# A graph layer pair on eight cores: every SBUF tile moved to a multiple of 64 bytes

## The chip, the cores and the metric

The kernel runs on the eight cores of one Trainium2 chip. Each core gets 4 of the 32 batch entries and its own copy of the weights; the cores don't talk to each other. The metric is the device time of the slowest core in microseconds.

## What is computed

Two residual graph layers over `x` (32 x 256 x 512), each on a normalised and rectified input:

```python
h = jnp.maximum(_layernorm(x, axis=-1), 0.0)
x = x + _L0_gnn_ref(h, L0_gnn_wq, L0_gnn_wk, adj, L0_gnn_bm)
h = jnp.maximum(_layernorm(x, axis=-1), 0.0)
x = x + _L1_gnn_ref(h, adj, L1_gnn_W_lang, L1_gnn_W_grav, L1_gnn_W_V, L1_gnn_W_O, ...)
```

The first layer scores all pairs of the 512 nodes (`scores = q[:, None, :] + k[:, :, None]`, a leaky slope, a softmax), gathers `h` with that attention and multiplies by the adjacency. The second makes `z_l` and `z_g` from `h`, the gram matrix of each, one kernel from a cosine and one from a distance (`exp(-d2 / (2 sigma^2))`), masks both with the adjacency, normalises their rows, mixes them, and applies the mix to `h W_V^T W_O^T`.

## The kernel before

Every product is made of two-part operands: a tile X is split into `X_hi` (type fp32r) and `X_lo`, the rest, and `product` (L246 to L251) issues three matmuls for each depth tile: `lhs_lo * rhs_hi`, `lhs_hi * rhs_lo`, `lhs_hi * rhs_hi`. The second operand is the moving one: it streams through TensorE (256, 258 or 512 columns of 4 bytes), while the first, 128 columns wide, is loaded as weights ahead of the matmul (PEld in the profile). In a row of the trace the moving operand stands first behind the arrow: the moving tiles are `ht` in the z products (`bank<-ht_hi,w_lo`), `z_hi` and `z_half` in the y products (L1230, L1231), `wvo`, `att` and `u` in the 512-column ones, `adj_t` in the feature products (258 columns: 256 of the transposed adjacency and two weight columns), and `ident` in every transpose (L1105).

The four batch entries go through a pipeline written out by hand: `TURNS` is 6, and in turn t each engine works on entry t (first layer, "a"), t-1 (second layer up to its kernel matrix, "b") and t-2 (application of that matrix, "k"). The order on each engine is the order of the code. On TensorE (L1197 on) a turn is: features of the next entry, z products with the transposes of the k entry between them, the k product, messages, y products, transposes of y, the mixed products (`mixed_nodes`, moving `wvo`), transposes of the nodes. Semaphores tie the engines: ScalarE rounds a PSUM bank to the `hi` part (`z_hi` L531, `u_hi` L502, `kt_hi` L627), VectorE then makes the `lo` part from the same bank (`low_part`, L243 and L244), and TensorE waits for both. On ScalarE `copy_y` (L555) stands ahead of the rectified messages (`msg` L662), on which VectorE's residual (`x` L1026) waits. At the start of a turn TensorE waits for `u_split[0]`, the `lo` part of the mixed product that VectorE makes at the end of the turn before.

Tiles in SBUF are allocated one behind the other in the order of the `sb` calls (L41); each size is rounded up to 32 bytes per partition. The function `sb` is the whole of what decides where a tile lies.

Of the kernel before, what the change touches and what calls it, by code (L numbers as in the profile page):

```python
# [18 lines left out]
P = 128  # L19
CORES = 8  # L20
F32 = mybir.dt.float32
F32R = mybir.dt.float32r
# [9 lines left out]
def program(nc, x, adj, adj_t, small_in, w_lang_t, w_grav_t, w_fold, out):  # L32


    B, _, CT, D = x.shape
    C = CT * P
# [2 lines left out]

    with ExitStack() as ctx:  # L40
        def sb(name, shape, dt=F32):  # L41
            return ctx.enter_context(nc.sbuf_tensor(name, shape, dt))

        def sem(name):
            return ctx.enter_context(nc.semaphore(name))
# [1 line left out]
        def sems(name, n):  # L47
            return [sem(f"{name}_{k}") for k in range(n)]

        ident = sb("ident", [P, P])  # L50
        ones_col = sb("ones_col", [P, 1])[:]
        minus_half = sb("minus_half", [P, 4])
        adj_off = sb("adj_off", [P, CT, C])
        adj_t_hi = sb("adj_t_hi", [P, CT, C + 2], F32R)
        adj_t_lo = sb("adj_t_lo", [P, CT, C + 2], F32R)
        small = sb("small", [P, 3 * CT + 2])
        wqk = small[:, 0:2 * CT].rearrange("p (t s) -> p t s", t=CT)
        bm_col = small[:, 2 * CT:3 * CT]
# [1512 lines left out]
```

## Time and profile before

| | us |
|---|---|
| time, median of 3 runs (169.23 to 169.91) | 169.32 |
| span of the profiled execution, slowest core | 168.5 |
| spans of all cores | 166.0 to 168.5 |
| PE busy | 161.3 |
| DVE busy | 141.9 |
| ACT busy | 85.5 |

The span is counted from the first to the last instruction of a core; the time holds what lies around it too. PE is TensorE's matmuls, PEld its weight loads, DVE VectorE, ACT ScalarE, POOL GpSimd. A matmul's own duration in a row (277 ns for 256 columns) contains the pipeline's length; what one costs in a row of many is the distance from its start to the next start. "PEclk" is the granted clock of TensorE as a share of its upper level, 2.4 GHz.

### The profile page before, as it was taken

Reading aid. Unit: us, or ns where it says so; the run is one execution under the profiler, and the core shown is the slowest. Engines: PE = TensorE matmul, PEld = TensorE weight load, DVE = VectorE, ACT = ScalarE, POOL = GpSimd, SP = SyncE. Lnnn points to the kernel's source line nnn. Section 1 sums busy time; section 2 is a strip of 40 time slices with the busy share of each in tenths; the row PEclk is TensorE's granted clock in tenths of the full one; section 3 lists DMA queues with packets and bytes.
Section 4 is the critical chain, followed back from the end, with each engine's and each line's share of the span. In section 5 each row is a group of like instructions: output and inputs, shape, how many; then the busy total and the mean of one; then the engine's idle time right before and its main releaser. Section 6 shows DMA issues by size and latency. Waiting matters only on the chain.

```text
span 168.5 us, 2884 instructions; the slowest of 8 cores (166.0 to 168.5 us)
## 1 busy us (share of the span) xinstructions
PE 161.3 (96%) x1081; PEld 146.2 (87%) x1081; DVE 141.9 (84%) x371; ACT 85.5 (51%) x149; POOL 22.3 (13%) x40
## 2 busy tenths in 40 slices
PE   6999999999999999999999999999999999999970
PEld 6998788899989989999889899998898999987660
DVE  0799999699999999999998989979999894159960
ACT  3388829778993525464925135625061546423200
POOL 1303263160030040011000400000004000020000
PEclk9999999999999999999999999999999999999998
DMA  5899501900000030000020000000020000000052
GB/s 125 269 318 282 182 12 24 257 32 6 0 0 4 3 122 0 0 4 2 0 106 22 0 0 0 4 0 0 9 118 4 0 0 4 0 0 0 0 204 49
DMA packets 3325, 9.10 MB, mean 54 GB/s; under 512 B 496, under 2 KB 752, under 8 KB 3312
## 3 DMA queue, kind: packets, MB, share of 16 engines
q1 hardware_dynamic: 3168, 8.91, 17.0%
q8 instruction: 9, 0.15, 0.4%
q14 instruction: 4, 0.03, 0.1%
q10 hardware_dynamic: 144, 0.00, 0.0%
HBM read 6.82 MB, written 2.10 MB: 53 GB/s over the span
## 4 chain that ended last, share of the span: by engine, by line
PE 87%; DVE 8%; issue 1%; POOL 1%; ACT 0%; POOLq 0%; DVEq 0%
PE bank L249 15%; PE bank L251 15%; PE bank L250 15%; PE bank L1105 13%; PE bank L1264 5%; PE bank L1231 5%; PE bank L1230 5%; PE bank L1265 4%; PE bank L1273 4%; PE bank L1288 2%; PE bank L1123 1%; DVE stats L699 1%; PE bank L1132 1%; PE bank L1134 1%; DVE msg L903 1%
## 5 line engine op out<-in xcount | busy, mean ns | idle before, releaser
L249 PE MATMUL bank<-ht_hi,w_lo 128*128 128x256 f32 x120 | 33.9, 282 | 0.0
L251 PE MATMUL bank<-ht_hi,w_hi 128*128 128x256 f32 x120 | 33.3, 277 | 0.0
L250 PE MATMUL bank<-ht_lo,w_hi 128*128 128x256 f32 x120 | 33.3, 277 | 0.0
L249 PEld LDWEIGHTS bank<-ht_hi,w_lo 128*128 128x128 f32 x120 | 22.6, 189 | 0.1
L250 PEld LDWEIGHTS bank<-ht_lo,w_hi 128*128 128x128 f32 x120 | 22.5, 188 | 0.1
L251 PEld LDWEIGHTS bank<-ht_hi,w_hi 128*128 128x128 f32 x120 | 22.5, 188 | 0.0
L531 ACT ACTIVATE z_hi<-bank 128x512 fp32r<-128x512 f32 x16 | 9.4, 589 | 12.0 <-PE bank L251 12.0
L1231 PE MATMUL bank<-z_half,z_hi 128*128 128x256 f32 x64 | 15.5, 283 | 0.0
L1230 PE MATMUL bank<-z_hi,z_lo 128*128 128x256 f32 x64 | 15.5, 283 | 0.0
L391 POOL TENSOR_TENSOR rstd<-var,minus_half 128x2 f32<-128x2 f32 x7 | 5.8, 822 | 62.2 <-DVE var L1038 61.9
L244 DVE TENSOR_TENSOR z_lo<-bank,z_hi 128x512 fp32r<-128x512 f32 x16 | 11.0, 685 | 3.2 <-ACT z_hi L531 2.9
L249 PE MATMUL bank<-wvo_hi,ht_lo 128*128 128x512 f32 x32 | 13.5, 423 | 0.0
L1264 PE MATMUL bank<-att_hi,ah_lo 128*128 128x512 f32 x32 | 12.9, 405 | 0.1
L251 PE MATMUL bank<-wvo_hi,ht_hi 128*128 128x512 f32 x32 | 12.6, 394 | 0.0
L1265 PE MATMUL bank<-att_hi,ah_hi 128*128 128x512 f32 x32 | 12.5, 392 | 0.0
L250 PE MATMUL bank<-wvo_lo,ht_hi 128*128 128x512 f32 x32 | 12.5, 390 | 0.0
L1231 PEld LDWEIGHTS bank<-z_half,z_hi 128*128 128x128 f32 x64 | 12.2, 191 | 0.1
L1230 PEld LDWEIGHTS bank<-z_hi,z_lo 128*128 128x128 f32 x64 | 12.2, 191 | 0.1
L606 ACT ACTIVATE att_hi<-att 128x1024 fp32r<-128x1024 f32 x8 | 8.1, 1054 | 5.9 <-DVE att L923 5.9
L502 ACT ACTIVATE u_hi<-bank 128x512 fp32r<-128x512 f32 x6 | 3.6, 601 | 14.7 <-PE bank L251 14.7
L539 ACT ACTIVATE z_half<-z_hi 128x512 fp32r<-128x512 f32 x16 | 10.1, 634 | 0.5
L557 ACT ACTIVATE y_gram<-bank 128x512 f32<-128x512 f32 x8 | 4.8, 597 | 9.9 <-PE bank L1231 9.7
(201 smaller groups left out, 416.4 us busy)
## 6 DMA issues: line engine op xcount, KB each, us to landing
xs<-in_x SPq DMA_DIRECT2D x3, 512.0 KB, 6.1
y_gram<-in_w_fold SPq DMA_DIRECT2D x2, 512.0 KB, 7.0
y_gram<-in_w_lang_t SPq DMA_DIRECT2D x2, 512.0 KB, 4.9
out_x<-x SPq DMA_DIRECT2D x2, 512.0 KB, 2.8
out_x<-x SPq DMA_DIRECT2D x3, 256.0 KB, 2.6
xs<-in_x SPq DMA_DIRECT2D x2, 256.0 KB, 4.0
lang_grav<-in_w_fold SPq DMA_DIRECT2D x1, 512.0 KB, 9.0
x<-in_w_fold SPq DMA_DIRECT2D x1, 512.0 KB, 10.1
```

The lines of the kernel that those rows point to most:

```text
L244: nc.vector.tensor_tensor(lo, full, hi.bitcast(F32), ALU.subtract).then_inc(done, 1)
L249: nc.tensor.matmul(dst, lhs_lo, rhs_hi, start=(begins and n == 0), stop=False)
L250: nc.tensor.matmul(dst, lhs_hi, rhs_lo, start=False, stop=False)
L251: last = nc.tensor.matmul(dst, lhs_hi, rhs_hi, start=False, stop=(ends and n == len(pairs) - 1))
L531: nc.scalar.activation(z_hi[:, w, 2 * h:2 * h + 2, :], bank[:, 4 + 2 * w + h, :].rearrange("p (t c) -> p t c", t=2), ACT.Copy).then_inc(z_ ...
L539: nc.scalar.activation(z_half[:, w, rows, :], z_hi[:, w, rows, :].bitcast(F32), ACT.Copy, scale=0.5).then_inc(z_half_made[w][h], 1)
L606: nc.scalar.activation(att_hi[:, 2 * h:2 * h + 2, :], att[:, 2 * h:2 * h + 2, :], ACT.Copy).then_inc(att_hi_made[h], 1)
L1105: last = nc.tensor.transpose(dst, src, ident[:])
L1230: nc.tensor.matmul(dst, z_lo[:, w, e, nodes], z_hi[:, w, e, :], start=n == 0, stop=False)
L1231: last = nc.tensor.matmul(dst, z_hi[:, w, e, nodes], z_half[:, w, e, :], start=False, stop=n == DT - 1)
L1264: nc.tensor.matmul(dst, ah_lo[:, n, outs], att_hi[:, n, :], start=n == 0, stop=False)
L1265: nc.tensor.matmul(dst, ah_hi[:, n, outs], att_hi[:, n, :], start=False, stop=False)
```

## The change

`sb` allocates a filler of 32 bytes behind every tile whose size, rounded up to 32 bytes, is an odd number of such steps, so that the next tile starts at a multiple of 64. `adj_t_hi` and `adj_t_lo` get rows of 272 elements (1088 bytes) in place of 258 (1032 bytes) and are used through a view of the first 258.

```diff
         def sb(name, shape, dt=F32):
-            return ctx.enter_context(nc.sbuf_tensor(name, shape, dt))
+
+            tile = ctx.enter_context(nc.sbuf_tensor(name, shape, dt))
+            size = 4
+            for n in shape[1:]:
+                size *= n
+            if (size - 1) // 32 % 2 == 0:
+                ctx.enter_context(nc.sbuf_tensor(f"{name}_end", [P, 8], F32))
+            return tile
...
-        adj_t_hi = sb("adj_t_hi", [P, CT, C + 2], F32R)
-        adj_t_lo = sb("adj_t_lo", [P, CT, C + 2], F32R)
+        adj_t_hi = sb("adj_t_hi", [P, CT, C + 16], F32R)[:, :, 0:C + 2]
+        adj_t_lo = sb("adj_t_lo", [P, CT, C + 16], F32R)[:, :, 0:C + 2]
```

The start addresses in the two built programs, in bytes of a partition:

| tile | before | mod 64 | after | mod 64 |
|---|---|---|---|---|
| ident | 16512 | 0 | 16512 | 0 |
| adj_off | 17088 | 0 | 17152 | 0 |
| adj_t_hi, row tile 0 / 1 | 19136 / 20168 | 0 / 8 | 19200 / 20288 | 0 / 0 |
| adj_t_lo, row tile 0 / 1 | 21216 / 22248 | 32 / 40 | 21376 / 22464 | 0 / 0 |
| w_hi, w_lo, wvo_hi, wvo_lo, xs, x2, all tiles of 1 KB and more behind them | 23392 and on | 32 | 23744 and on | 0 |

No instruction is added, removed or moved: the rows of PE (866), DVE, ACT, POOL and SP stand in the same order with the same shapes in both built programs. 27 fillers are allocated, and nothing reads or writes them.

## Rows read from the trace of the kernel before

**Rows 1.** The page: span of the slowest core, busy time, share, instructions

```profile
span 168.5 us, 2884 instructions; the slowest of 8 cores (166.0 to 168.5 us)
PE 161.3 (96%) x1081; PEld 146.2 (87%) x1081; DVE 141.9 (84%) x371; ACT 85.5 (51%) x149; POOL 22.3 (13%) x40
```

**Rows 2.** The page's chain that ended last, shares by engine

```profile
PE 87%; DVE 8%; issue 1%; POOL 1%; ACT 0%; POOLq 0%; DVEq 0%
```

**Rows 3.** Busy time by stretch: us, then each engine (x instructions), clock, DMA, GB/s

```profile
31.60:64.20 32.60, 32.53 (x234) 30.09 (x234) 31.22 (x72) 21.87 (x39) 6.50 (x9) 1.00 0.13 36
64.20:99.20 35.00, 35.00 (x244) 32.30 (x244) 33.13 (x95) 17.07 (x31) 3.27 (x7) 1.00 0.04 16
99.20:134.00 34.80, 34.80 (x249) 32.28 (x248) 32.10 (x92) 14.51 (x28) 2.00 (x3) 1.00 0.04 16
134.00:150.50 16.50, 16.50 (x139) 16.19 (x138) 8.73 (x28) 8.14 (x14) 0.40 (x2) 1.00 0.00 1
```

**Rows 4.** DVE's waits at 8.6:31.6, 31.6:64.2, 64.2:99.2: total us, times, longest

```profile
DVE qk L805 <- PE bank L1288: 0.2, 1, 0.2
...
DVE ht_lo L816 <- ACT ht_hi L509: 0.6, 1, 0.6
...
DVE x L1026 <- ACT msg L662: 0.7, 1, 0.7
DVE u_lo L244 <- ACT u_hi L502: 0.4, 1, 0.4
```

**Rows 5.** DVE's waits in turn 3 (99.2:134), and PE's transposes ahead of the first

```profile
DVE kt_lo L244 <- ACT kt_hi L627: 1.2, 1, 1.2
DVE ht_lo L816 <- ACT ht_hi L509: 0.3, 1, 0.3
...
109.20 0.60 PE L1105 MATMUL bank<-ident,lang_grav 128*128 128x128 f32 x4
```

**Rows 6.** Start times of z products, first and last of 34 in a row

```profile
75.03 0.28 PE L251 MATMUL bank<-ht_hi,w_hi 128*128 128x256 f32 x1
...
78.77 0.28 PE L251 MATMUL bank<-ht_hi,w_hi 128*128 128x256 f32 x1
```

**Rows 7.** The same timeline earlier in that turn, first and last of 34

```profile
70.23 0.28 PE L251 MATMUL bank<-ht_hi,w_hi 128*128 128x256 f32 x1
...
74.12 0.28 PE L251 MATMUL bank<-ht_hi,w_hi 128*128 128x256 f32 x1
```

**Rows 8.** Timeline of y products, first and last of 11 in a row

```profile
146.73 0.28 PE L1231 MATMUL bank<-z_half,z_hi 128*128 128x256 f32 x1
...
147.93 0.28 PE L1231 MATMUL bank<-z_half,z_hi 128*128 128x256 f32 x1
```

**Rows 9.** Timeline of 512-column products, first and last of 16 in a row

```profile
152.83 0.39 PE L251 MATMUL bank<-wvo_hi,ht_hi 128*128 128x512 f32 x1
...
156.26 0.40 PE L251 MATMUL bank<-wvo_hi,ht_hi 128*128 128x512 f32 x1
```

**Rows 10.** Timeline of the transposes at the end of turn 1 (xcount merged)

```profile
62.67 1.04 PE L1105 MATMUL bank<-ident,att 128*128 128x128 f32 x8
63.54 0.60 PE L1105 MATMUL bank<-ident,cols 128*128 128x128 f32 x4
64.20 0.36 PE L249 MATMUL bank<-adj_t_hi,h_lo 128*128 128x258 f32 x1
```

**Rows 11.** Timeline of the first feature products (xcount merged)

```profile
9.73 0.64 PE L1288 MATMUL bank<-adj_t_hi,h_lo 128*128 128x258 f32 x4
10.21 1.12 PE L1288 MATMUL bank<-adj_t_lo,h_hi 128*128 128x258 f32 x8
11.17 0.64 PE L1288 MATMUL bank<-adj_t_hi,h_lo 128*128 128x258 f32 x4
```

**Rows 12.** DVE groups by line and shape: busy us, mean ns, idle before

```profile
L244 DVE TENSOR_TENSOR att_lo<-att,att_hi 128x1024 fp32r<-128x1024 f32 x8 | 9.6, 1212 | 0.0
L244 DVE TENSOR_TENSOR ah_lo<-bank,ah_hi 128x512 fp32r<-128x512 f32 x10 | 6.7, 685 | 0.0
```

## The prediction

> **What bounds the kernel now.** I read the page first: TensorE is busy for 161.3 of 168.5 us, and VectorE for 141.9 [rows 1]. The chain that ended last goes through PE for 87% and through DVE for 8% [rows 2]. That looks like a kernel whose time falls as its matmuls do. The table by stretch says otherwise for the middle: DVE is busy for 31.22 of 32.60 us in turn 1, 33.13 of 35.00 in turn 2 and 32.10 of 34.80 in turn 3, at a granted clock of 1.00, the level of 2.4 GHz; only from 134.0 to 150.5 does DVE have time to spare (8.73 of 16.50) [rows 3]. So two engines are full at once from 31.6 to 134 us, and what faster matmuls give there is limited by the time in which DVE now stands idle. The waits of DVE show that time and who causes it: 0.2 on PE before turn 1, 0.6 in turn 1, 0.7 and 0.4 in turn 2 [rows 4], 1.2 and 0.3 in turn 3 [rows 5].
>
> Next, what a matmul costs, from start to start. The z products, 256 columns, run at (78.77 - 75.03) / 33 = 113.3 ns [rows 6]. The same products earlier in that turn, behind a transpose, run at (74.12 - 70.23) / 33 = 117.9 ns [rows 7]. The y products, also of 256 columns, take 1.20 / 10 = 120 ns [rows 8], and 512 columns 3.43 / 15 = 228.7 ns [rows 9]. A column per cycle at 2.4 GHz would be 106.7 ns for 256, so all of these lose 6 to 12%. The moving tiles of all of them lie at 32 mod 64. One moving operand lies at a multiple of 64 for the whole kernel, the identity: eight transposes take (63.54 - 62.67) / 8 = 108.7 ns each [rows 10], in the type fp32, not fp32r, and of 128 columns, so the likeness to 256 columns of fp32r is of cycles only.
>
> **The change, part by part.** No instruction changes its place or its shape, so there is one term: whether a matmul gets cheaper when the tiles move, and how much of that reaches the end.
>
> *The price.* 256 columns of 4 bytes are 1024 bytes: 16 blocks of 64 from a multiple of 64, but 17 from 32 mod 64. 17/16 of 106.7 ns is 113.3 ns, just what the z products take [rows 6]. That exactness is my reason to expect a gain. Against it stand three rows. By the same count 512 columns touch 33 blocks, 220.0 ns, and they take 228.7 [rows 9]; y should be at 113.3 and is at 120 [rows 8]. And the feature products: row tile 0 of `adj_t_hi` already lies at 0 mod 64, and four of them take (10.21 - 9.73) / 4 = 120 ns; the eight of `adj_t_lo`, four at 32 and four at 40, take (11.17 - 10.21) / 8 = 120 ns too [rows 11]. The aligned one is no faster. By blocks that can be so: 1032 bytes touch 17 blocks from any of these starts. But they take 120 where the count says 113.3. The count is thus a pattern, not a proven mechanism. The bounds: nothing saved at the one end, all down to 106.7 ns per 256 columns at the other; a loss is a rival, below. I take 108.7 ns per 256 columns, the rate of the one moving tile that is aligned throughout [rows 10]. A z product then saves 4.6 ns in the state of [rows 6] and 9.2 in that of [rows 7], a y product 11.3, a 512-column one 228.7 - 217.4 = 11.3, a feature product at most 10.
>
> The Trainium skill ("TensorE: Matmul & The Clock Gate", Back-to-back issue gap) gives N/2.4 + 2.5 ns for warm matmuls back to back, 109.2 for 256 columns and 215.8 for 512. The products of this trace lie above it by 4.1 ns and more; by the page's figures the sum below would come out the same within an estimated 0.2 us.
>
> *What reaches the end.* PE's matmuls in a turn follow from its loops: 2 x 4 x 4 x 3 = 96 z products, 36 of which stand in the slow state between two transposes [rows 7], 32 of y, 60 of 512 columns (24 mixed, 24 messages, 12 of the k product), 24 features. In turn 2 they save 60 x 4.6 + 36 x 9.2 + 32 x 11.3 + 60 x 11.3 + 24 x 10 ns = 1.9 us of 35.0. By stretch:
> - 8.6 to 31.6: DVE's wait of 0.2 on the feature products [rows 4] is covered by their gain of 24 x 10 ns; with the matmuls behind them I take 0.3.
> - Turn 1: DVE waits 0.6 for `ht_hi` [rows 4], which hangs on transposes of nodes that DVE and ScalarE normalise themselves. At its end PE waits for DVE: twelve transposes from 62.67 take until 63.97, and the features start at 64.20 [rows 10], when the `lo` part of the mixed product is there. I take 0.
> - Turn 2: the wait of 0.7 for `msg` ends when ScalarE has copied y, so it is on PE; the 0.4 for `u_hi` is on PE too [rows 4]. PE is ahead by over 1 us by then. I take 1.0 of 1.1.
> - Turn 3: the wait of 1.2 for `kt_hi` is on PE's transposes at 109.20 [rows 5], 10 us into the turn, where PE has won about 1.9 x 10 / 35 = 0.55; later 0.3 for `ht_hi` [rows 5]. I take 0.85.
> - 134.0 to 150.5 is PE's alone [rows 3]: 88 z products x 4.6, 32 y and 7 of 512 columns x 11.3 = 0.8.
> - From 158 to the end PE has 12 products of 512 columns and 12 of 256, 0.27, less DVE's steps between them: 0.2.
>
> Sum: 0.3 + 0 + 1.0 + 0.85 + 0.8 + 0.2 = 3.15 us. The profiled span of 168.5 becomes 165.4. The median of the runs is 169.32, 0.8 above that span, which I carry over: 166.2 us. With PE's price at 106.7 the terms that DVE limits hardly grow, and the sum is about 3.9: 165.4.
>
> *The other engines.* VectorE's subtraction costs 685 ns at 512 columns and 1212 at 1024, so (1212 - 685) / 512 = 1.03 ns a column [rows 12], and none of its tiles but the mask lies at a multiple of 64. No row shows a DVE operation wholly on aligned tiles. The bounds: nothing, or the 1/17 that z would lose of its columns, 31 ns for 512. Then DVE would no longer hold PE back, each turn would fall by PE's 1.9, and the sum would be 0.3 + 5.7 + 0.8 + 0.2 = 7.0: 162.3. I take nothing, as no step of DVE's rows is in a ratio of blocks. The DMAs keep sizes and order; 0.
>
> **The rivals.** *No change.* The loss of 1/16 may belong to fp32r matmuls and not to where their data lies: an aligned one takes 120 ns like the others [rows 11], and 228.7 for 512 columns is twice 113.3 and a little, as a charge by columns would be and a charge by border would not [rows 6, 9]. Time: 169.3, within 0.4. A rule of the Trainium skill speaks for it ("Advanced Engine Details and Errata", SBUF Cachelines): lines of SBUF are of 16 bytes, and 32 mod 64 is a start of a line already. By that only the second row tiles of `adj_t`, at 8 mod 16, would gain, and the trace doesn't bear it out for them: 120 ns with half at 40, 120 from 0 [rows 11].
>
> *Slower.* A chain of z products goes at 113.3 or at 117.9 with the same tiles [rows 6, 7], and y at 120 [rows 8]; what differs is how the weight loads fall against the stream. With stream and weights both at 0 mod 64 they could meet in each product, as y's seem to. At y's 120 ns for all 384 z products, whose mean is now some 115, PE gets 384 x 5 ns = 1.9 us longer, and as PE has no idle time in the turns [rows 3] it all shows: 171.2. It decides from a mean above 115.
>
> *One block, not a rate.* A gain of one block, 6.7 ns, for a matmul of any size but the features: turn 2 gives 188 x 6.7 = 1.3 us in place of 1.9, and by the same steps 0.2 + 0 + 0.9 + 0.65 + 0.85 + 0.15 = 2.75: 166.6. It belongs to the forecast's case.
>
> **How the numbers follow.** A measurement of this kernel tells about 0.5% from no change, 0.85 us. Forecast (matmuls cheaper, held back by DVE): 0.58, own range 164.5 to 168.2. No change: 0.30. Slower: 0.12. So faster 0.57, same 0.31, slower 0.12. The range from 164.0 to 169.9 takes in the whole of no change and leaves out the slower case and the lowest end of DVE's bound.
>
> **What would show it.** In the profile after, z products at 109 to 110 ns in both states, y at 109 to 113, 512 columns at 216 to 220, transposes as before. DVE's waits in turns 2 and 3 go from 1.1 and 1.5 us to about half or less, and PE shows waits on DVE that it doesn't have now. If the steps of z stay at 113.3, the block count was a coincidence; if they fall but the time doesn't, the limit by DVE was set too low; if DVE's 685 falls, DVE gains as well and the time goes under 164.

## The result, and the profile after

The changed kernel takes 171.48 us (median of 4 runs, 171.31 to 171.72) against 169.27 before (4 runs, 169.05 to 169.91). The ratio is 1.012, with a 95% interval of 1.0093 to 1.0147: slower by 1.2%. The forecast, 166.2, is wrong, and so is its range, which ends at 169.9; the time lies at the rival called *Slower* (171.2).

The two profiled executions end on different cores (core 3 before, core 7 after), and their slowest spans, 168.5 and 168.6, don't show the loss. The medians of the dies do: 166.7 and 166.6 before, 168.3 and 168.3 after. On core 3 before, TensorE's last product starts at 162.91 us and 5.6 us of span follow; on core 7 after, it starts at 164.86 and 3.7 follow. Over the eight cores its median start goes from 162.9 to 164.8. First the page of the changed kernel, span and busy time, then the groups of the z and y products. All lines of code stand 7 later than before.

```profile
span 168.6 us, 2884 instructions; the slowest of 8 cores (167.5 to 168.6 us)
PE 163.1 (97%) x1081; PEld 147.9 (88%) x1081; DVE 142.3 (84%) x371; ACT 85.7 (51%) x149; POOL 22.1 (13%) x40
...
L256 PE MATMUL bank<-ht_hi,w_lo 128*128 128x256 f32 x120 | 34.5, 288 | 0.0
L257 PE MATMUL bank<-ht_lo,w_hi 128*128 128x256 f32 x120 | 33.9, 282 | 0.0
L258 PE MATMUL bank<-ht_hi,w_hi 128*128 128x256 f32 x120 | 33.9, 282 | 0.0
...
L1237 PE MATMUL bank<-z_hi,z_lo 128*128 128x256 f32 x64 | 15.5, 283 | 0.0
L251 DVE TENSOR_TENSOR z_lo<-bank,z_hi 128x512 fp32r<-128x512 f32 x16 | 11.0, 686 | 3.8 <-ACT z_hi L538 3.8
```

The z groups of the kernel before (its third group, `ht_lo,w_hi`, has the numbers of the second line):

```profile
L249 PE MATMUL bank<-ht_hi,w_lo 128*128 128x256 f32 x120 | 33.9, 282 | 0.0
L251 PE MATMUL bank<-ht_hi,w_hi 128*128 128x256 f32 x120 | 33.3, 277 | 0.0
```

PE has 1.8 us more than in [rows 1]; DVE and ACT have what they had to within 0.4 us, and DVE's subtraction of 512 columns takes 686 ns where [rows 12] has 685. The z products last 288 and 282 ns where they lasted 282 and 277. That their steps have changed is read from the timeline of PE in turn 2: first and last of 34 products in a row behind the transposes, then of 34 further on, as in [rows 7] and [rows 6].

```profile
70.90 0.28 PE L258 MATMUL bank<-ht_hi,w_hi 128*128 128x256 f32 x1
...
74.85 0.28 PE L258 MATMUL bank<-ht_hi,w_hi 128*128 128x256 f32 x1
...
75.75 0.28 PE L258 MATMUL bank<-ht_hi,w_hi 128*128 128x256 f32 x1
...
79.70 0.28 PE L258 MATMUL bank<-ht_hi,w_hi 128*128 128x256 f32 x1
```

Both are 3.95 / 33 = 119.7 ns. The 117.9 and the 113.3 of before are gone, and z now goes at the step of the y products. The other matmuls have stayed. Timeline rows of the changed kernel: the first feature products and the transposes (xcount merged), y, and 512 columns.

```profile
9.64 0.64 PE L1295 MATMUL bank<-adj_t_hi,h_lo 128*128 128x258 f32 x4
10.12 1.13 PE L1295 MATMUL bank<-adj_t_lo,h_hi 128*128 128x258 f32 x8
11.08 0.64 PE L1295 MATMUL bank<-adj_t_hi,h_lo 128*128 128x258 f32 x4
...
63.19 1.04 PE L1112 MATMUL bank<-ident,att 128*128 128x128 f32 x8
64.06 0.60 PE L1112 MATMUL bank<-ident,cols 128*128 128x128 f32 x4
64.71 0.36 PE L256 MATMUL bank<-adj_t_hi,h_lo 128*128 128x258 f32 x1
...
148.69 0.28 PE L1238 MATMUL bank<-z_half,z_hi 128*128 128x256 f32 x1
...
149.89 0.28 PE L1238 MATMUL bank<-z_half,z_hi 128*128 128x256 f32 x1
...
154.78 0.39 PE L258 MATMUL bank<-wvo_hi,ht_hi 128*128 128x512 f32 x1
...
158.20 0.39 PE L258 MATMUL bank<-wvo_hi,ht_hi 128*128 128x512 f32 x1
```

Features 0.48 / 4 and 0.96 / 8 = 120 ns [rows 11], transposes 0.87 / 8 = 109 [rows 10], y 1.20 / 10 = 120 [rows 8], 512 columns 3.42 / 15 = 228 [rows 9]: every row tile, `z` tile and `wvo` tile that has been moved to a multiple of 64 costs what it cost. Where the time went can be read from the same rows. The first feature product of turn 2 starts 0.51 us later (64.71 against 64.20), behind 96 z products; the last y product before the final stretch starts 1.96 later (149.89 against 147.93), behind all 384. That is 0.51 / 96 = 5.3 ns for each z product, and (1.96 - 0.51) / 288 = 5.0, as the step's rise from a mean of some 115 to 120 would have it.

The table by stretch of the changed kernel (us, then the busy time of each engine with its instructions, clock, DMA), and all of DVE's waits in turns 2 and 3:

```profile
64.20:99.60 35.40, 35.35 (x243) 32.45 (x241) 33.21 (x95) 17.06 (x31) 3.27 (x7) 1.00 0.04 16
99.60:135.00 35.40, 35.40 (x251) 32.87 (x250) 32.26 (x91) 14.92 (x28) 2.00 (x3) 1.00 0.04 16
```

```profile
DVE x L1033 <- ACT msg L669: 0.7, 1, 0.7
DVE sum_cols L951 <- PE bank L1112: 0.4, 1, 0.4
...
DVE kt_lo L251 <- ACT kt_hi L634: 1.2, 1, 1.2
DVE z_lo L251 <- ACT z_hi L538: 0.4, 2, 0.2
DVE u_lo L251 <- ACT u_hi L509: 0.3, 1, 0.3
DVE q_max L884 <- PE bank L1112: 0.3, 1, 0.3
DVE ht_lo L823 <- ACT ht_hi L516: 0.3, 1, 0.3
```

PE is busy in all of both turns at a granted clock of 1.00, so its extra time shows in full. DVE waits in turn 2 for 1.1 us as before, and in turn 3 for 2.5 us. Before, its waits there were the two of [rows 5] and three more, 2.3 us in all, so they have hardly changed:

```profile
DVE u_lo L244 <- ACT u_hi L502: 0.4, 1, 0.4
...
DVE z_lo L244 <- ACT z_hi L531: 0.2, 1, 0.2
DVE q_max L877 <- PE bank L1105: 0.2, 1, 0.2
```

### The profile page after: what moved, and what is told of

The parts are those of the page before. It is cut to its first block, busy times and chain, and to the rows that moved or that the text cites. A ratio compares the mean times of both kernels' runs of the same rounds, so it can differ in the third digit from the quotient of the medians.

```text
span 168.5 us, 2884 instructions; the slowest of 8 cores (167.5 to 168.6 us)
## 1 busy us (share of the span) xinstructions
PE 163.3 (97%) x1081; PEld 148.1 (88%) x1081; DVE 142.3 (84%) x371; ACT 85.7 (51%) x149; POOL 22.2 (13%) x40
## 4 chain that ended last, share of the span: by engine, by line
PE 85%; DVE 10%; ACT 1%; issue 1%; POOL 1%; POOLq 0%; DVEq 0%
PE bank L256 15%; PE bank L258 15%; PE bank L257 15%; PE bank L1112 13%; PE bank L1271 5%; PE bank L1238 5%; PE bank L1237 5%; PE bank L1272 4%; PE bank L1280 4%; PE bank L1295 2%; DVE att L930 1%; DVE stats L706 1%; DVE msg L910 1%; DVE x L1033 1%; DVE z_lo L251 1%
## 5 line engine op out<-in xcount | busy, mean ns | idle before, releaser
L256 PE MATMUL bank<-ht_hi,w_lo 128*128 128x256 f32 x120 | 34.5, 288 | 0.0
L257 PE MATMUL bank<-ht_lo,w_hi 128*128 128x256 f32 x120 | 33.9, 282 | 0.0
L258 PE MATMUL bank<-ht_hi,w_hi 128*128 128x256 f32 x120 | 33.9, 282 | 0.0
L257 PEld LDWEIGHTS bank<-ht_lo,w_hi 128*128 128x128 f32 x120 | 23.0, 191 | 0.1
```

The lines of the kernel that those rows point to most:

```text
L256: nc.tensor.matmul(dst, lhs_lo, rhs_hi, start=(begins and n == 0), stop=False)
L257: nc.tensor.matmul(dst, lhs_hi, rhs_lo, start=False, stop=False)
L258: last = nc.tensor.matmul(dst, lhs_hi, rhs_hi, start=False, stop=(ends and n == len(pairs) - 1))
```

## The experiments

What the change did beside the start at 64: the fillers add 576 bytes between `w_lo` and `ht_hi`. The distance from the weights `w` to the moving tile `ht` was 122560 bytes, 192 mod 256 (the remainder on division by 256), and is 123136, 0 mod 256. For y, moving `z_hi` or `z_half` and weights `z_lo` or `z_hi`, it is a multiple of 8192 in both kernels. All of `ht_hi`, `ht_lo`, `w_hi`, `w_lo` and their depth tiles differ among themselves by multiples of 512, so one number speaks for all z products. Theory R: the distance sets the step. Theory A: the aligned tiles themselves cost more. The first expectations speak of the distance mod 256 or less, the later ones of mod 128 or mod 1024, as the theory then stood.

**A gap in the changed kernel.** All tiles stay at multiples of 64; only the distance changes, by 192, 64 or 128 bytes.

```diff
         w_lo = sb("w_lo", [P, 2, DT, D], F32R)
+        sb("gap", [P, 48])
```

> The changed kernel with a filler of 192 bytes behind w_lo: all tiles stay at multiples of 64, but the moving tiles ht lie 448 bytes (192 modulo 256) away from the weight tiles w, as in the kernel before, in place of 256 (0 modulo 256). Theory R (what counts is the distance between the moving tile and the weights that are loaded beside it, modulo 256 or less): z products go back to 113 to 118 ns, time 169.3 +- 0.5 us. Theory A (a start at a multiple of 64 itself costs): z products stay at 120 ns, time 171.5.

Measured: 169.82 us (169.15 to 170.16), ratio to before 1.0023 (0.999 to 1.0056). This is the upper edge of what theory R named, and the loss is gone, as far as the interval tells, with every tile aligned. Its timeline of PE in turn 2, the same two chains:

```profile
70.03 0.28 PE L259 MATMUL bank<-ht_hi,w_hi 128*128 128x256 f32 x1
...
73.56 0.28 PE L259 MATMUL bank<-ht_hi,w_hi 128*128 128x256 f32 x1
74.47 0.28 PE L259 MATMUL bank<-ht_hi,w_hi 128*128 128x256 f32 x1
...
78.21 0.28 PE L259 MATMUL bank<-ht_hi,w_hi 128*128 128x256 f32 x1
```

3.53 / 30 = 117.7 ns and 3.74 / 33 = 113.3: both states of before, from tiles that begin at 0 mod 64. Theory A falls, and so does the count of blocks: 16 blocks of 64 bytes cost what 17 were said to cost.

A smaller gap:

```diff
+        sb("gap", [P, 16])
```

> As e1, with a filler of 64 bytes: distance 64 modulo 256. Theory R with banks by 64-byte blocks: z products off the 120 ns, at 113 to 118, time about 169.3; if 113.3 is 17 blocks of 64 and the stream now starts on a block, 107 to 109 ns and time near 168. Theory A: 120 ns, 171.5.

Measured: 170.15 us, ratio 1.0054 (1.0026 to 1.0083): between the times of the two theories, with a z step of 116.6 ns on average, inside theory R's. The second chain of its timeline,

```profile
75.42 0.28 PE L259 MATMUL bank<-ht_hi,w_hi 128*128 128x256 f32 x1
...
79.31 0.28 PE L259 MATMUL bank<-ht_hi,w_hi 128*128 128x256 f32 x1
```

takes 3.89 / 33 = 117.9 ns, where the kernel before has 113.3. And one of 128 bytes:

```diff
+        sb("gap", [P, 32])
```

> As e1, with a filler of 128 bytes: distance 128 modulo 256. Theory R with a period of 128: z products stay at 120 ns, 171.5; with a period of 256 or more: 113 to 118 ns, 169.3. Theory A: 120 ns, 171.5.

Measured: 171.43 us, ratio 1.0136 (1.0117 to 1.0154), as the change without a gap. That is what theory R with a period of 128 said, and not what it said with 256. The z step is 118.9 ns on average, and the loads of the weights are not those of the changed kernel (191 ns, shown below):

```profile
L258 PEld LDWEIGHTS bank<-ht_lo,w_hi 128*128 128x128 f32 x120 | 22.7, 189 | 0.1
```

**A gap in the kernel before.** No tile is aligned by it; 64 bytes make the distance 0 mod 256.

```diff
         w_lo = sb("w_lo", [P, 2, DT, D], F32R)
+        sb("gap", [P, 16])
```

> The kernel before with a filler of 64 bytes behind w_lo and nothing else: all tiles stay at 32 modulo 64, but ht now lies 768 bytes (0 modulo 256) away from w, in place of 704 (192 modulo 256). Theory R: z products at 120 ns, time 171.5, though no tile is aligned. Theory A: nothing changes, z at 113 to 118 ns, 169.3.

Measured: 171.53 us, ratio 1.0142 (1.0127 to 1.0157). This is the loss of the change, from 64 bytes that nobody reads, with `ht` still at 32 mod 64. First and last of 34 z products behind the transposes in its timeline, and its group of weight loads (xcount, busy us, mean ns):

```profile
71.65 0.28 PE L252 MATMUL bank<-ht_hi,w_hi 128*128 128x256 f32 x1
...
75.60 0.28 PE L252 MATMUL bank<-ht_hi,w_hi 128*128 128x256 f32 x1
```

```profile
L251 PEld LDWEIGHTS bank<-ht_lo,w_hi 128*128 128x128 f32 x120 | 22.9, 191 | 0.1
```

3.95 / 33 = 119.7 ns. The load of `w_hi` has become longer too, 191 ns. The same groups of the kernel before (z, then y), of the changed one and of the first experiment:

```profile
L250 PEld LDWEIGHTS bank<-ht_lo,w_hi 128*128 128x128 f32 x120 | 22.5, 188 | 0.1
L1230 PEld LDWEIGHTS bank<-z_hi,z_lo 128*128 128x128 f32 x64 | 12.2, 191 | 0.1
```

```profile
L257 PEld LDWEIGHTS bank<-ht_lo,w_hi 128*128 128x128 f32 x120 | 23.0, 191 | 0.1
```

```profile
L258 PEld LDWEIGHTS bank<-ht_lo,w_hi 128*128 128x128 f32 x120 | 22.6, 188 | 0.1
```

Where the distance is 0 mod 256, in z after and in y before, loads and products are both slower: 191 and 120 ns, against 188 and 113 to 118. A load runs while another product streams, and the two may disturb each other; that both get longer is shown, that the one delays the other, and where, is not.

Gaps of 32 and 96 bytes put `ht` at 0 mod 64 and leave `w` at 32:

```diff
+        sb("gap", [P, 8])
```

> The kernel before with a filler of 32 bytes behind w_lo: the distance from the weights w to the moving ht is 736 bytes, 96 modulo 128, and ht starts at a multiple of 64. If the cost follows how far the two lie apart modulo 128, z lies between its values at 64 (113 to 118 ns) and at 0 (120): about 117, time 169.3 to 170.8. If only equal 64-byte blocks collide, z is as in the kernel before, 169.3. Theory A (the start of the moving tile at a multiple of 64 costs) gives 120 ns and 171.5.

Measured: 171.44 us (170.75 to 172.34), ratio 1.0126 (1.0085 to 1.0167). The range by the distance is missed, and the time is theory A's; but z steps at 118.3 ns on average and not at its 120.

```diff
+        sb("gap", [P, 24])
```

> As e5 with a filler of 96 bytes: distance 800, 32 modulo 128. By distance modulo 128 this is the same case as e5 seen from the other side: z about 117 ns, 169.3 to 170.8. Theory A: 120 ns, 171.5.

Measured: 170.46 us, ratio 1.0069 (1.0046 to 1.0092), with a z step of 116.7 ns. Theory A's 171.5 is missed. The two gaps were to be one case seen from two sides, and their steps differ by 1.6 ns: how near the tiles lie mod 128 is not the whole rule. A moving tile at a multiple of 64 gains nothing in either.

**The two halves of the change.** The rows of 1088 bytes alone shift all tiles behind them together, and the distance stays. The fillers alone are the changed kernel with the old rows.

```diff
-        adj_t_hi = sb("adj_t_hi", [P, CT, C + 2], F32R)
-        adj_t_lo = sb("adj_t_lo", [P, CT, C + 2], F32R)
+        adj_t_hi = sb("adj_t_hi", [P, CT, C + 16], F32R)[:, :, 0:C + 2]
+        adj_t_lo = sb("adj_t_lo", [P, CT, C + 16], F32R)[:, :, 0:C + 2]
```

> The kernel before with the rows of 1088 bytes alone; every other tile stays at 32 mod 64, all shifted together, and ht_hi stays 704 bytes (mod 1024), that is 64 mod 128, from the weights. If the distance decides: z at 113 to 114 ns, 169.3 us, no change. If the longer rows cost something by themselves: 170 us or more, and the feature products above 120 ns.

Measured: 169.94 us (10 runs), ratio 1.0034 (1.0002 to 1.0065): the distance is kept, and 0.3% is added where none was expected. Its z step is 115.6 ns on average where the kernel before has 114.6, which is 0.4 us for 384 products; why isn't known.

```diff
-        adj_t_hi = sb("adj_t_hi", [P, CT, C + 16], F32R)[:, :, 0:C + 2]
-        adj_t_lo = sb("adj_t_lo", [P, CT, C + 16], F32R)[:, :, 0:C + 2]
+        adj_t_hi = sb("adj_t_hi", [P, CT, C + 2], F32R)
+        adj_t_lo = sb("adj_t_lo", [P, CT, C + 2], F32R)
```

> The changed kernel with the old rows of 1032 bytes: the fillers alone. ht_hi lies 256 bytes (mod 1024), 0 mod 128, from the weights. If the distance decides: z at 120 ns and 171.5 us, as the whole change. If the rows were part of the loss: below 171.

Measured: 171.34 us, ratio 1.0118 (1.0081 to 1.0156). The fillers alone lose what the whole change loses, within the intervals.

**The other way round: y.** If the distance sets the step, y can be made faster. The matmul of `z_half` is turned round, so that both of y's products stream `z_hi`; then 64 bytes behind `z_hi` part it from both weights.

```diff
-                        last = nc.tensor.matmul(dst, z_hi[:, w, e, nodes], z_half[:, w, e, :], start=False,
+                        last = nc.tensor.matmul(dst, z_half[:, w, e, nodes], z_hi[:, w, e, :], start=False,
```

> The kernel before with the second y product turned round: weights z_half, moving z_hi, in place of weights z_hi, moving z_half. The sum is the same; now z_hi is moving in both and the weights are z_lo and z_half, each a multiple of 8192 bytes from it, 0 modulo 128. By the distance y stays at 120 ns and the time at 169.3; if y's 120 came from reading weights and stream from one tile, y falls to 113 to 118 ns and the time by 0.3 to 0.5 us.

Measured: 169.14 us (10 runs), ratio 0.9987 (0.9953 to 1.002), y at 120 ns, so it isn't that weights and stream come from one tile. With the gap added:

```diff
         z_hi = sb("z_hi", [P, 2, DT, C], F32R)
+        sb("gap", [P, 16])
```

> As e7, with a filler of 64 bytes behind z_hi, so that z_lo and z_half lie 64 modulo 128 from the moving z_hi. By the distance y falls from 120 to 113 to 118 ns: 128 products x 2 to 7 ns are 0.3 to 0.9 us of PE; turn by turn DVE holds part of it back, the stretch behind 134 us gives 32 x 2 to 7 = 0.1 to 0.2. Time 168.7 to 169.2. If the distance were a matter of the w and ht tiles alone: 120 ns, 169.3.

Measured: 168.84 us (12 runs, 168.22 to 169.61), ratio 0.9967 (0.9944 to 0.999). First and last y product of 31 in a row in its timeline, and y's weight loads:

```profile
144.78 0.28 PE L1232 MATMUL bank<-z_hi,z_half 128*128 128x256 f32 x1
...
148.18 0.28 PE L1232 MATMUL bank<-z_hi,z_half 128*128 128x256 f32 x1
```

```profile
L1231 PEld LDWEIGHTS bank<-z_hi,z_lo 128*128 128x128 f32 x64 | 12.1, 188 | 0.1
```

3.40 / 30 = 113.3 ns and 188: y now does what z does in the kernel before. Its mean step is 115.7 ns, as other chains of it go at 117.9. This version is faster than both kernels, by 0.3% of the one before (0.1 to 0.6).

**All pairs 64 mod 128 apart.** The version above, with three more gaps of 64 bytes, behind `ah_lo`, `shift2` and `u_lo`.

```diff
         ah_lo = sb("ah_lo", [P, DT, C], F32R)
+        sb("gap_a", [P, 16])
...
         shift2 = sb("shift2", [P, 1])
+        sb("gap_b", [P, 16])
...
         u_lo = sb("u_lo", [P, CT, D], F32R)
+        sb("gap_c", [P, 16])
```

> The turned y product with its gap (168.84 us before), and three more gaps of 64 bytes, so that att and ah, and u and kt, lie 64 mod 128 apart too, while ht stays 64 mod 128 from w and wvo. If the distance mod 128 also holds for 512 columns: the messages and the k product fall from 226 to 228 ns per product towards 220, 36 x 7 ns a turn, some 0.25 us each turn, and 168.1 to 168.4 us in all. If the 512-column products don't answer to it, as wvo's didn't when its distance went from 704 to 256: 168.8 us.

Measured: 170.27 us (12 runs), ratio 1.0064 (1.0038 to 1.0091). Both numbers on record are missed, on two counts. The gaps took `ht` from 704 to 832 mod 1024, which is 64 mod 128 as before but 64 mod 256 in place of 192. Two z products, 33 steps apart, and two groups of 512 columns, here and then in the kernel before:

```profile
76.08 0.28 PE L255 MATMUL bank<-ht_hi,w_hi 128*128 128x256 f32 x1
...
79.97 0.28 PE L255 MATMUL bank<-ht_hi,w_hi 128*128 128x256 f32 x1
```

```profile
L254 PE MATMUL bank<-wvo_lo,ht_hi 128*128 128x512 f32 x32 | 12.7, 395 | 0.0
...
L254 PE MATMUL bank<-u_lo,kt_hi 128*128 128x512 f32 x12 | 4.7, 394 | 0.0
```

```profile
L250 PE MATMUL bank<-wvo_lo,ht_hi 128*128 128x512 f32 x32 | 12.5, 390 | 0.0
...
L250 PE MATMUL bank<-u_lo,kt_hi 128*128 128x512 f32 x12 | 4.7, 390 | 0.0
```

z stands at 3.89 / 33 = 117.9 ns where it had 113.3, and these groups of 512 columns last 395 and 394 ns where both lasted 390 before. Their moving tiles lie 192 mod 256 from the weights here, and lay at 64 (`wvo`) and 0 (`u`) before: the distance at which z and y go fastest is not the best for 512 columns. The messages, moved from 0 to 64, gained nothing either.

**All kernels in one table.** The step of z is the mean distance from the start of a `ht_lo,w_hi` product to the next start, over the 1024 of eight cores that start at least 17 us after TensorE's first matmul. The rows are ordered by the distance, moving tile minus weights.

| distance mod 256 | kernel | z step, ns | us, median |
|---|---|---|---|
| 192 | before | 114.6 | 169.27 |
| 192 | y turned round | 114.7 | 169.14 |
| 192 | y turned round, gap | 114.8 | 168.84 |
| 192 | after, gap 192 | 115.0 | 169.82 |
| 192 | rows alone | 115.6 | 169.94 |
| 64 | after, gap 64 | 116.6 | 170.15 |
| 32 | before, gap 96 | 116.7 | 170.46 |
| 64 | all at 64 | 117.6 | 170.27 |
| 224 | before, gap 32 | 118.3 | 171.44 |
| 128 | after, gap 128 | 118.9 | 171.43 |
| 0 | after | 119.5 | 171.48 |
| 0 | fillers alone | 119.6 | 171.34 |
| 0 | before, gap 64 | 119.6 | 171.53 |

Kernels of one distance stand together (only 32 falls between the two of 64), and aligned and unaligned kernels are mixed in the order. Each of 32, 128 and 224 was measured in one kernel alone, and the steps follow no simple curve. y fits: 119.7 in the kernel before, at 0 mod 256; 115.7 and 114.9 with the two gaps, at 192. The price of the change follows: (119.5 - 114.6) x 384 = 1.9 us, of 2.2 measured (1.6 to 2.5 by the interval). That 0 is slower than 64 and 192 was named ahead and came out. The modulus of 256 was read off the table afterwards, and the one run made to tell it from 128, the gap of 128 bytes, spoke for 128. Against 128 stand two things. The weight loads last 191 ns at 0 and 189 at 128. And 64 and 192 differ, though not in the steps themselves: of the 88 chains of z products in a kernel (twelve or more in a row, on eight cores), 58 to 69 go at 113 to 115 ns at a distance of 192 and only 20 and 9 at a distance of 64, the rest at 117.5 to 118.5. So it is not settled which of the two it is. A longer one is unlikely: z after the change lies at 256 mod 512 and y at 0, and both take 120 ns.

## Why the prediction was wrong

- **Two engines full at once, other engines 0.** The reading stands: PE has no idle time in the turns, and DVE's subtraction costs what it cost, 686 and 685 ns.
- **The price of a product.** This step failed. It took 17/16 of 106.7 ns for a sign that a start at 32 mod 64 costs a block, and went on with 108.7 ns for a product of aligned tiles. The first experiment has aligned tiles at 113.3 and 117.7 ns. The exact ratio was a coincidence; three rows that the prediction itself named (y at 120, 512 columns at 228.7, the feature products from 0 mod 64 at 120) spoke against it, and the forecast kept a chance of 0.58 all the same. In place of the savings of 4.6 to 11.3 ns a product, z lost 4.9 (114.6 to 119.5) and y, the 512-column and the feature products stayed where they were in the rows above. The working treated the address of one operand. What mattered was a pair: z and y differed by 6.7 ns in the trace of before, with both moving tiles at 32 mod 64, and their distances to the weights were the visible difference. The Trainium skill ("TensorE: Matmul & The Clock Gate", Back-to-back issue gap) gives the N/2.4 + 2.5 ns that the prediction quotes for an isolated matmul; the fast chains of z and y step at 113.3 ns in these runs, not at its 109.2.
- **What reaches the end.** The 3.15 us had nothing to be taken from. The term for turn 3 also counted too little of DVE's waiting: it went by the two waits of [rows 5], 1.5 us, and all five are 2.3. Of the limit by DVE little was tried: y's gain of 119.7 - 115.7 = 4.0 ns for 128 products is 0.5 us, and 0.6 came out by the ratio, with an interval of 0.2 to 0.9. How much of a larger gain DVE would hold back is open.
- **No change.** The reason behind this rival is right as far as it goes: alignment to 64 is worth nothing that the runs show. The rule of the Trainium skill that was weighed for it, "Advanced Engine Details and Errata", SBUF Cachelines, agrees: 32 mod 64 is the start of a line of 16 bytes already, and 113.3 is measured from 32 and from 0. The gain that it would allow the second row tiles of `adj_t`, from 8 mod 16 to 0, isn't seen: the feature products take 120 ns before and after. The time was not 169.3, since moving tiles moves them against each other.
- **Slower.** The mechanism, weight loads that meet the stream in each product, fits the loads of 191 in place of 188 ns, though it isn't shown, and z at 128 and 224 is slow with loads of 189 and 188 to 189. Its price is borne out by 119.7 ns for z, and its time by 171.48 against 171.2. Its condition, both at 0 mod 64, is wrong: z goes at 113.3 with both there, and at 119.7 with both at 32, 0 mod 256 apart. The point "above 115" was the right one, as the mean of before was 114.6. That the change put `ht` just there came of its 576 bytes of fillers, which the prediction didn't look at, so the hit is in part luck. With 0.12 it was priced low all the same.
- **One block, not a rate.** Falls with the count of blocks.
- The sign named ahead, z still at 113.3, would have shown the coincidence alone; that they rose shows a mechanism that the sum didn't have. DVE's waits didn't fall to half, as named: 1.1 us in turn 2 and 2.5 in turn 3, against 1.1 and 2.3.

The Trainium skill ("TensorE: Matmul & The Clock Gate", Step-by-step: what each phase is for) gives TensorE two independent read ports of SBUF and says that loading the next weights takes no read bandwidth from the running matmul. By that the distance of the two would not matter, and z would stay at 114.6 ns in all thirteen kernels. The runs differ: 119.5 to 119.6 ns, with loads of 191, wherever the distance is 0 mod 256.

## What to carry to other kernels

Before pricing an alignment, compare rows of the same shape in the trace by the distance between their two operands, not by the start of one: here 64 bytes between two tiles are worth 1.4%, and any change of a tile's size between them can turn that. Where TensorE is the bound and its 256-column products step at 120 ns with loads of 191, try a gap between weights and moving tile; where z had 113 already, no shift tried here made it faster. Keep the distances when tiles are added or resized, or the comparison measures the shift and not the edit.

## What the runs showed of the hardware

- For 256 fp32r columns at a granted clock of 1.00, the step between products hangs on the distance from weights to moving tile: 119.5 to 119.6 ns at 0 mod 256, 118.9 at 128, 118.3 at 224, 116.6 to 117.6 at 32 and 64, 114.6 to 115.6 at 192. Loads of 191 ns go with 0 alone, those at 128 and 224 last 188 to 189. Whether the period is 128 or 256 is open.
- At 0 the step is steady; at 192 and 64 a chain goes at 113.3 or at 117.9 with the same tiles, and which one it falls into differs from chain to chain. What decides it is open.
- 512-column products don't follow that order: 228.7 ns before and 228 after while the distance of `wvo` and `ht` changed, and the two groups shown are longer by 4 to 5 ns in the last experiment. Their best distance wasn't looked for.
